# A relational graph layer with its edges packed into 806 whole tiles instead of 840 padded ones, its tiles taken as 840 pairs of tile and row group

**Profile.** One profiled execution on the slowest core, in us unless ns is written; L12 is line 12 of the kernel. 1 busy time (PEld: TensorE's weight loads), 2 busy tenths in 40 slices (PEclk: granted clock), 3 DMA queues, 4 the chain that ended last, 5 costly groups with the idle time before them and its releaser, 6 DMA issues.

```text
span 4262.2 us, 55642 instructions
## 1 busy us (share of the span) xinstructions
PE 3111.2 (73%) x13926; PEld 1823.4 (43%) x13926; DVE 2434.5 (57%) x9103; ACT 857.5 (20%) x1992; POOL 2752.4 (65%) x2839
## 2 busy tenths in 40 slices
PE   7799957777677777767767677787776555556998
PEld 4455424334343344333334333344333433334776
DVE  9988855554555556555555555465554333335999
ACT  2599801001001000001001001001000000002665
POOL 0777777777777772777777777547777777772000
PEclk9899978998988998998999999899997555556999
DMA  4100013323323337223323332543333111114554
GB/s 155 44 2 2 2 45 83 77 71 80 81 71 78 82 72 176 72 71 78 83 71 76 84 72 73 74 170 78 82 71 85 53 52 53 53 53 76 186 193 140
DMA packets 377130, 343.02 MB, mean 80 GB/s; under 512 B 263666, under 2 KB 327722, under 8 KB 376712
## 3 DMA queue, kind: packets, MB, share of 16 engines
q0 software_dynamic: 90368, 165.49, 17.2%
q1 hardware_dynamic: 83112, 113.25, 7.9%
q10 hardware_dynamic: 203360, 60.73, 5.9%
HBM read 232.12 MB, written 107.13 MB: 80 GB/s over the span
## 4 chain that ended last, share of the span: by engine, by line
POOL 62%; issue 20%; PE 9%; DVE 5%; DMA 2%; ACT 1%; SPq 0%; POOLq 0%; DVEq 0%; ACTq 0%
POOL region L817 54%; POOL scattered_edges L800 8%; PE ps L958 2%; PE ps L929 2%; PE ps L986 2%; DMA region<-x_of_type,arrays 1%; DVE region L340 1%; DVE region L608 1%; PE ps L919 1%; PE ps L961 1%; DVE region L580 0%; ACT ps L1037 0%; PE ps L908 0%; ACT region L1048 0%; DVE arrays L368 0%
## 5 line engine op out<-in xcount | busy, mean ns | idle before, releaser
L817 POOL DMA_INDIRECT region<-x_of_type,arrays x2520 | 2415.3, 958 | 914.4 <-issue 764.0
L908 PE MATMUL ps<-oh,region 128*128 128x102 f32 x5040 | 1269.4, 342 | 708.8 <-DMA region<-x_of_type,arrays 690.5
L441 DVE TENSOR_SCALAR oh<-iota_w,arrays 128x102 f32<-128x102 f32 x2528 | 729.4, 294 | 1698.0 <-PE ps L908 1695.7
L919 PE MATMUL ps<-region 128*128 128x510 f16 x4200 | 1405.9, 411 | 343.9 <-issue 196.2
L908 PEld LDWEIGHTS ps<-oh,region 128*128 128x128 f32 x5040 | 1001.4, 228 | 1450.2 <-DMA region<-x_of_type,arrays 1273.1
L919 PEld LDWEIGHTS ps<-region 128*128 128x128 f16 x4200 | 434.9, 113 | 548.6 <-issue 526.1
L505 DVE TENSOR_TENSOR region<-region,ps 128x102 f32 x2520 | 647.9, 257 | 4.3 <-issue 3.6
L1048 ACT COPY region<-ps 128x510 f32<-128x510 f32 x155 | 89.8, 579 | 2477.6 <-PE ps L919 2477.2
L800 POOL DMA_INDIRECT scattered_edges<-region x304 | 332.7, 1095 | 207.2 <-DVE ends L398 109.4
L887 PE MATMUL ps<-region 128*128 128x420 f16 x2016 | 361.3, 341 | 23.2 <-ACT region L1025 23.2
L1025 ACT ACTIVATE region<-region 128x128 f16<-128x128 f16 x1008 | 348.6, 393 | 36.7 <-DVE region L418 26.9
(11 more groups left out here) (173 smaller groups left out, 1482.2 us busy)
## 6 DMA issues: line engine op xcount, KB each, us to landing
region<-x_of_type,arrays POOLq DMA_INDIRECT x2520, 2.5
edge_counts<-region ACTq DMA_DIRECT2D x155, 255.0 KB
arrays<-edge_counts SPq DMA_DIRECT2D x40, 960.0 KB, 4.9
x_of_type<-region SPq DMA_DIRECT2D x50, 576.0 KB, 3.6
edge_absent<-region ACTq DMA_DIRECT2D x155, 127.5 KB
region<-edge_absent SPq DMA_DIRECT2D x40, 480.0 KB, 4.1
x_of_type<-x0st SPq DMA_DIRECT2D x51, 192.0 KB, 1.8
scattered_edges<-region POOLq DMA_INDIRECT x304, 2.3
```

The source lines that it names most:

```text
L441: ins = nc_.tensor_scalar(oh[:, t % U, 0:RB], iota_r, rowf[:, t % NT:t % NT + 1], None, ALU.is_equal)
L817: pool.indirect_dma_start(out=grow[:, t % GR, :], out_offset=None, in_=xt, in_offset=bass.IndirectOffsetOnAxis(ap=gix[:, t:t + 1], axis=0) ...
L908: mm = pe.matmul(ps[:, 6 + n % 2, t * RB:(t + 1) * RB], grow[:, u % GR, :], oh[:, u % U, 0:RB], start=True, stop=True)
L919: mm = pe.matmul(ps[:, c, 0:CW], cl[:, q % CR, c * P:(c + 1) * P], cr[:, q % CR, :], start=False, stop=False, skip_group_check=True)
```

**Old kernel.**

- median of 3 runs: 4265.5 us (4264.33 to 4266.9)
- profiled execution: 4263.91 us, its span 4262.2 us
- granted TensorE clock, mean: 0.861 of full speed
- TensorE busy (PE / weight loads PEld): 3111.2 us, 73% / 1823.4 us, 43%
- VectorE (DVE) busy: 2434.5 us, 57%
- ScalarE (ACT) busy: 857.5 us, 20%
- GpSimd (POOL) busy: 2752.4 us, 65%
- chain of work that ended last: POOL 62%, issue 20%, PE 9%, DVE 5%, DMA 2%, ACT 1%

**Task.**

```python
def reference(x, src, dst, edge_type_9, L0_gnn_weights, L0_gnn_biases, L1_gnn_beta):
    # x (3125, 128) f32; src, dst (103125,) i32 with dst sorted; edge_type (103125,) in 0..8
    # weights (3, 9, 128, 128), biases (3, 9, 128)
    # edge_index = [src, dst]: sums go to row src, values come from row dst
    out = x
    for l in range(3):
        X = einsum('ne,ref->rnf', out, weights[l])
        msg = X[edge_type, dst] + biases[l][edge_type]
        hidden = segment_sum(msg, src, num_segments=3125)
        out = relu(hidden) if l + 1 < 3 else hidden
    x = layernorm(x + out)
    # then one attention layer over the same edges and a self loop per node:
    #   alpha = beta * cosine(x[row], x[col]), softmax over the edges of a row, weighted sum of x[col]
    return layernorm(x + attention(x, edge_index))
```

**Modification.** The edges are now placed without holes between groups: 806 tiles (`GT`) are gathered per layer instead of 840. A tile in which one group ends and the next begins is used twice, once for each group: TensorE goes over 840 pairs (`NT`) of tile and group, and the one-hot of a pair masks the edges of the other group. The gathered tile's slot, in a ring of 62, is read into a register of TensorE's queue, eight pairs at a time, and so is the tile up to which the gathers must have landed; the SyncE queue counts the landed gathers in order in one semaphore. Operands are swapped: the one-hot (102 columns) is stationary and the gathered tile (128 columns) moves, so that sums have nodes in the partitions (`hn`, 102 x 31 x 128) and are turned by 31 transposes behind each layer. The tables of the pairs are made ahead of the first gather: 20 small steps of VectorE among its one-hots of the sort, and after the sort seven transposes, copies and matmuls on TensorE and ScalarE that pick each tile's 128 rows out of the pairs. The counts' matmuls now wait once for all five banks, and their registers are read five at a time.

```diff
-GR = 24
+GR = 62
 BODY = 24
+PAIRS = 8
...
-    KW = NT + GR
-    RINGS = GR // SLOTS
+    KW = NT + BODY
+    GT = -(-E // P)
+    LAP = MB - 1
...
+        def slots_at(k):
+
+            return nc.values_load_multi_w_load_instructions(
+                slot_at[0:1, bass.ds(k * PAIRS, PAIRS)], engines=[mybir.EngineType.PE], min_val=0, max_val=(GR - 1) * D,
...
# VectorE: the sums, with nodes in the partitions
-                    h = hA[:, bass.ds(bs[t], RB)]
-                    nc_.tensor_tensor(h, h, ps[:, 6 + n % 2, t * RB:(t + 1) * RB], ALU.add).then_inc(s_add, 1)
+                    h = hn[0:RB, bass.ds(bs[t], D)]
+                    nc_.tensor_tensor(h, h, ps[0:RB, 6 + n % 2, t * D:(t + 1) * D], ALU.add).then_inc(s_add, 1)
+
+            def take_turned(l, n, relu):
+                lo, hi = SLOTS * n * RB, min(SLOTS * n + SLOTS, MB) * RB
+                dve.wait_ge(s_tn, HN * (l - 1) + n + 1)
+                if relu:
+                    nc_.tensor_scalar(hB[:, lo:hi], ps[:, 5 + n % XB, 0:hi - lo], 0.0, None, ALU.max).then_inc(s_feat, 1)
...
-                    dve.wait_ge(s_add, NT * l + 2 * SLOTS)
-                    for n in range(XN):
-                        nc_.tensor_scalar(hB[:, n * XU * P:(n + 1) * XU * P], hA[:, n * XU * P:(n + 1) * XU * P], 0.0,
-                                          None, ALU.max).then_inc(s_feat, 1)
-                    dve.wait_ge(s_feat, XN * l)
+                    for n in range(HN):
+                        take_turned(l, n, True)
...
# VectorE: the tables, between the sort's one-hots (plan: 20 steps) and after the sort
+                if t % 8 == 4 and t // 8 in MIDWAY:
+                    plan(MIDWAY.index(t // 8))
...
+            dve.wait_ge(s_pt, 1)
+            nc_.tensor_scalar(gix[:, 0:512], ps[:, 4, 0:512], -1.0, 0.0, ALU.add, ALU.max)
+            step(nc_.tensor_scalar(gix[:, 512:GT], ps[:, 5, 0:GT - 512], -1.0, 0.0, ALU.add, ALU.max), "rows")
...
# SyncE
+            def pass_on(l):
+                for t in range(GT):
+                    sp.wait_ge(s_g[t % GR], 16 * (ROUNDS * l + t // GR + 1))
+                    sp.sem_inc(s_seq, 1)
...
# GpSimd
-                for t in range(NT):
-                    n = NT * l + t
-                    if t % SLOTS == 0 and n >= GR:
-                        pool.wait_ge(s_used, n // SLOTS - RINGS + 1)
+                for t in range(GT):
+                    last = t + SLOTS - 1 - GR + LAP
+                    if t % SLOTS == 0 and t + SLOTS - 1 >= GR:
+                        pool.wait_ge(s_used, NT // SLOTS * l + last // SLOTS + 1)
                     pool.indirect_dma_start(
-                        out=grow[:, t % GR, :], out_offset=None, in_=xt,
+                        out=grow[:, t % GR * D:(t % GR + 1) * D], out_offset=None, in_=xt,
                         in_offset=bass.IndirectOffsetOnAxis(ap=gix[:, t:t + 1], axis=0),
                     ).then_inc(s_g[t % GR], 16)
...
# TensorE: behind the sort, and over the pairs
+            for c in range(TC):
+                w = min(P, NT - P * c)
+                mm = pe.transpose(ps[0:w, 6 + c // 4, c % 4 * P:(c % 4 + 1) * P], wide[:, P * c:P * c + w], ident[:, :])
...
+                        mm = pe.matmul(ps[:, 4 + lo // 512, lo % 512:lo % 512 + hi - lo], wordt[0:w, P * c:P * c + P],
+                                       pick[0:w, c, lo - SLO[c]:hi - SLO[c]], start=False, stop=False,
+                                       skip_group_check=True)
...
-                    pe.wait_ge(s_g[u % GR], i * (16 * BODY // GR) + 16 * ((first + u) // GR + 1))
+                    if u % PAIRS == 0:
+                        at = slots_at((i * BODY + u) // PAIRS)
+                        due = values_of(pe, tile_due, (i * BODY + u) // PAIRS, GT, PAIRS // SLOTS, 1)
                     if t == 0:
+                        reg_wait(pe, s_seq, due[u % PAIRS // SLOTS] + GT * l)
...
-                    mm = pe.matmul(ps[:, 6 + n % 2, t * RB:(t + 1) * RB], grow[:, u % GR, :], oh[:, u % U, 0:RB],
+                    mm = pe.matmul(ps[0:RB, 6 + n % 2, t * D:(t + 1) * D], oh[:, u % U, 0:RB], grow[:, bass.ds(at[u % PAIRS], D)],
                                    start=True, stop=True)
...
-                            ready = values_of(pe, b7, k, CG * (MB - 1) + 1, 1)[0]
+                            if q % CR == 0:
+                                ready = values_of(pe, b7, k // CR, CG * (MB - 1) + 1, CR)
                             pe.wait_ge(s_co, k + 1)
-                        if c % 2 == 0:
-                            reg_wait(pe, s_cz, ready + min(c + 1, CG - 1))
+                            reg_wait(pe, s_cz, ready[q % CR] + (CG - 1))
...
+            def turn_sums(l):
+                pe.wait_ge(s_add, NT * l + 2 * SLOTS)
+                for n in range(HN):
...
+                    for t in range(min(SLOTS, MB - SLOTS * n)):
+                        b = SLOTS * n + t
+                        mm = pe.transpose(ps[:, 5 + n % XB, t * RB:(t + 1) * RB], hn[0:RB, b * D:(b + 1) * D],
+                                          ident[0:RB, 0:RB])
+                    mm.then_inc(s_tn, 1)
```

More of the change, by code:

```diff
@@ L61, in gnn_program @@
     TURNS = NT // BODY
-    KW = NT + GR
-    RINGS = GR // SLOTS
+    KW = NT + BODY
+    GT = -(-E // P)
+    LAP = MB - 1
+    ROUNDS = GT // GR
+    assert GT + LAP <= NT and ROUNDS * GR == GT and GR >= LAP + BODY and NT % PAIRS == 0 and PAIRS % SLOTS == 0
+    SLOT_SHIFT = 16
+    SLOT_MUL = -(-(1 << SLOT_SHIFT) // GR)
+    assert GT * SLOT_MUL < 1 << 24 and all(t * SLOT_MUL >> SLOT_SHIFT == t // GR for t in range(GT))
+    HN = -(-MB // SLOTS)
+    TC = -(-NT // P)
+    PW = P + 32
+    SLO = [max(0, P * c - 32) for c in range(TC)]
+    SHI = [min(GT, P * c + P) for c in range(TC)]
+    assert LAP <= 32
     CP = 304
@@ L78, in gnn_program @@
     assert CP <= REST and EP % U == 0 and U == 2 * KR and HW <= 512 and NT <= 1 << DIGIT
-    assert BODY == GR and GR % U == 0 and BODY % U == 0 and U == 2 * SLOTS and ET <= KW and NT % SLOTS == 0
+    assert BODY % PAIRS == 0 and BODY % U == 0 and U == 2 * SLOTS and ET <= KW and NT % SLOTS == 0
     assert R * NP < 1 << ROW_BIT and RB <= P and ROW_BIT + 7 <= 2 * DIGIT and NB % JB == 0 and PAD_ROW <= NP
@@ L93, in gnn_program @@
     CW = JB * RB
-    assert CG <= 8 - XB and CW <= 512 and SLOTS * RB <= 512
+    assert CG <= 8 - XB and CW <= 512 and SLOTS * D <= 512
     CB = 10
@@ L154, in gnn_program @@
         sm = sb("sm", [P, 11, NK])
-        smi = sb("smi", [P, 2, NK], I32)
+        smi = sb("smi", [P, 3, NK], I32)
+        number = sb("number", [P, TC])
+        tilecol = sb("tilecol", [P, TC])
+        shiftcol = sb("shiftcol", [P, 1])
         stats = sb("stats", [P, NB, 6])
@@ L189, in gnn_program @@
         used[0] = 0
-        grow = part(GR * D).rearrange("p (u d) -> p u d", u=GR)
-        used[0] = max(GR * D, NP)
-        hA = part(NP)
+        hn = part(MB * D)
+        grow = part(GR * D)
+        pick = grow[:, 0:TC * PW].rearrange("p (c g) -> p c g", c=TC)
+        wordt = grow[:, TC * PW:TC * (PW + P)]
+        assert TC * (PW + P) <= GR * D and used[0] <= NK * ET // 2
         xst = part(XU * RF).rearrange("p (u w) -> p u w", u=XU)
+        gpair = xst.rearrange("p u w -> p (u w)")[:, 0:NT].bitcast(I32)
         cl = part(CR * CG * P // 2, F16).rearrange("p (u w) -> p u w", u=CR)
@@ L200, in gnn_program @@
         unit = part(NP).rearrange("p (b d) -> p b d", b=NB)
-        used[0] = max(GR * D, NP) + NP
+        hA = part(NP)
         ring = part(RING * SC).rearrange("p (u w) -> p u w", u=RING)
@@ L210, in gnn_program @@
         ltri = oh[:, 0, :]
+        shiftw = oh[:, 1, :]
+        spots = x0st[:, :, :].rearrange("p u w -> p (u w)").bitcast(I32)
+        slot_at, tile_due = spots[:, 0:NT], spots[:, NT:NT + NT // SLOTS]
         spare = oh[:, 2:8, :].rearrange("p u d -> p (u d)")
@@ L236, in gnn_program @@
         s_feat = sem("s_feat")
+        s_tn = sem("s_tn")
         s_xm = sem("s_xm")
@@ L240, in gnn_program @@
         s_g = [sem(f"s_g{u}") for u in range(GR)]
+        s_seq = sem("s_seq")
+        s_wt = sem("s_wt")
+        s_wc = sem("s_wc")
+        s_pt = sem("s_pt")
         s_oh = sem("s_oh")
@@ L283, in sums_at @@
             return nc.values_load_multi_w_load_instructions(
-                blkt[0:1, bass.ds(k * SLOTS, SLOTS)], engines=[mybir.EngineType.DVE], min_val=0, max_val=(MB - 1) * RB,
-                skip_runtime_bounds_check_because="blkt holds RB times a group from 0 to MB - 1, made in this program")[1]
+                blkt[0:1, bass.ds(k * SLOTS, SLOTS)], engines=[mybir.EngineType.DVE], min_val=0, max_val=(MB - 1) * D,
+                skip_runtime_bounds_check_because="blkt holds D times a group from 0 to MB - 1, made in this program")[1]
+        def slots_at(k):
+            return nc.values_load_multi_w_load_instructions(
+                slot_at[0:1, bass.ds(k * PAIRS, PAIRS)], engines=[mybir.EngineType.PE], min_val=0, max_val=(GR - 1) * D,
```

(151 more changed lines are left out.)

2 lines of the change are left out of this document (added).

**Forecast.** GpSimd's queue of gathers was taken to bound the kernel. 4265 - 128 (fewer gathers) + 10 (row picking) + 25 (turning sums) = 4172 us, with a few for stalls 4176 us, between 4145 and 4235.

**Effect.** Run time went down by 0.83%.

The changed kernel takes 4229.05 us (median of 8 runs, 4221.22 to 4234.94) against 4264.48 us for the kernel before in the same comparison (4261.0 to 4266.9): the ratio is 0.9917, with a 95% interval of 0.9906 to 0.9928, 35 us less. The profiled execution has a span of 4226.5 us against 4262.2 us. The forecast was 4176 us.

What follows compares the result with a forecast made beforehand.

Steps and rivals of the forecast that it cites:

- GpSimd's queue of gathers sets the pace: Where the change acts, GpSimd's issuing of 2520 gathers sets the time; it waited for TensorE only 3.0 us in all.
- The larger ring: Ring of slots for gathered tiles: by itself brings nothing, since GpSimd hardly waited for a slot.
- 34 fewer gathers a layer save 128 us: Gathers of three layers: 3 x 34 x 1.26 = 128 us saved, all on the path that sets the end.
- a gather costs 1.26 us whatever the other engines do: GpSimd's queue: 0.96 us a gather plus 0.30 us between gathers, about 1,060 us for a layer's 840.
- What is added before the first gather, put at 10 us: Between last scatter and first gather: transposes, copies and matmuls picking the tiles' rows add 10 us.
- The 16 us that the prediction took for this stretch: Kernel before, last scatter to first gather: 16 us passed, read from the profile, before the added row picking.
- What turning the sums adds, put at 25 us: Behind each of three layers: turning 31 blocks takes about 10 us in place of a shorter ReLU, 25 us in all.
- the two terms, 35 us in the forecast: Row picking before the first gather, 10 us, and turning the sums behind the layers, 25 us.
- TensorE stays below 1.21 us a pair: TensorE must do 840 pairs in the time of 806 gathers, 1.21 us a pair; expected near 0.9 us.
- The feared side: TensorE's register reads and waits lift a pair to 1.31 us or more, ending near 4425 us; chance of slower 0.10.

**Why the prediction was wrong, though it had the direction.**

The forecast was 4176 us, 89 us less than before, between 4145 and 4235 us; the kernel took 4229.1 us, 35 us less.

**The main cause of the outcome.** The change moved the sums' nodes into the partitions, so that VectorE's add covers 102 partitions in place of 128. Such adds, within unbroken runs of VectorE's small operations, hold GpSimd's gathers up: their mean rose from 958 to 997 ns, and 235 took more than 1100 ns where 10 had. That gave back 91 us of the 127 us that 102 fewer gathers saved. It is shown by four runs: with the add widened to 128 partitions (the full-height add; the matmul that feeds it is widened too) the changed kernel took 4130.1 us in place of 4229.1 us; the kernel before, with its add alone cut to 102 partitions, took 4354.2 us against 4267.4 us; with its add made longer (128 columns) at full height it took 4273.2 us; and in the changed kernel an add shortened to 102 columns, still over 102 partitions, gained nothing (4233.4 us).

**That GpSimd's queue of gathers sets the pace: right.** It waited for TensorE for 19.2 us in all after the change, and for 3.0 us before. In the stretch without the counts' work (the f16 matmuls for the attention layer's edge counts and VectorE's f16 one-hots for them) both kernels issue 320 or 321 gathers in 400 us. The larger ring brought nothing to be seen, as was said; no run changes it alone.

**That 34 fewer gathers a layer save 128 us: right in itself.** 102 gathers at 0.944 + 0.305 us are 127.4 us. With the full-height add the time that gathers take above 944 ns is 10.6 us below that of the kernel before (27.5 against 38.1 us), and the profiled span falls by 138.0 us (4262.2 to 4124.2 us), the median by 137 us (4267.4 to 4130.1 us).

**That a gather costs 1.26 us whatever the other engines do: wrong, and the step that failed.** The prediction took a mean of the kernel before as a constant, and put at nothing what the new add would do to it; a gather of the changed kernel costs 1.30 us (0.997 + 0.305). The row of the gathers before gave the warning: minimum 940 and median 944 ns, but maximum 1427 ns, and with the mean of 958 ns 38 us in all above 944 ns. Where no VectorE operation overlaps a gather it takes 944 ns in the mean after the change too (1033 gathers, 962 ns at most), and nearly all of the time above 944 ns lies in the 1385 that VectorE overlaps (1037 ns in the mean). The Trainium skill says on the page "SBUF — State Buffer", section "Who interferes with whom", that VectorE in a two-port mode, which `tensor_scalar` can enter, and GpSimd fully block one another. The trace agrees in that the long gathers lie where VectorE overlaps; whether the one-hots, which are `tensor_scalar` operations, ran in such a mode no run here shows. The same section says that a VectorE instruction with at most one SBUF input, outside those modes, does not contend. The add has one input in SBUF and one in PSUM, and yet its partition count alone moves the kernel before by 87 us. Here the measurement decides: such an add can at least decide how long GpSimd is held up in a run of such operations.

**What is added before the first gather, put at 10 us: too large.** From the start of the last scatter to the first gather it took 14.1 us in place of 9.7 us, 4.4 us more. (The 16 us that the prediction took for this stretch begin at a scatter with five more behind it; the sum does not use them.) The last scatter started 7.0 us earlier, which was not foreseen, so that the first gather starts 2.6 us sooner.

**What turning the sums adds, put at 25 us: too large.** From the end of a layer's last add to VectorE's first operation behind the turning or the ReLU it took 5.6, 7.0 and 6.5 us in place of 2.2, 2.4 and 1.3 us, 13.2 us more in all. Against that, the last add followed the last gather's start by 12.8, 12.3 and 8.8 us in place of 14.9, 15.7 and 12.8 us, 9.4 us less; this was not foreseen either. In the end the gaps between the layers grew by 1.5 us together, and the stretch behind the last gather by 1.2 us. So the two terms, 35 us in the forecast, cost 17.6 us, and 16.4 us of gains that nobody had forecast hid nearly all of it. That was luck, and it hid more than a third of the other error: 4265 - 127 + 0 + 91 = 4229 us.

**That TensorE stays below 1.21 us a pair: right as far as the waits show.** The feared side, in which register reads lift it to 1.31 us and the time to 4425 us, did not come. Reading registers for four pairs at a time in place of eight changed nothing (4229.3 us). TensorE still waited 474.9 us for gathers to be passed on. The mean granted clock fell from 0.861 to 0.818, at no cost to be seen: with the full-height add it was 0.825, and that kernel saved all that its fewer gathers promised.

**What stays open.** Why an add over 102 partitions keeps GpSimd out where one over 128 lets it in, at equal times of all VectorE's operations, is not shown by any run; nor is which count between 102 and 128, or which start partition, would do, nor whether the f16 one-hots themselves or only the longer runs that they make are needed for it. What the longer runs of VectorE's operations (22 back to back) cost was not parted either; with the full-height add they stayed (120 of them), and the time above 944 ns was 27.5 us, below that of the kernel before. Why the last scatter started earlier, and why the last add followed the last gather sooner, was not tested.

**What to carry to other kernels.**

Where GpSimd's DMA issues set the pace, read the spread of one issue (minimum, median, mean, maximum) before counting them. Here the mean above the median was time lost beside VectorE, and it grew when a VectorE operation changed shape, though that operation itself took no longer for its fewer partitions. When a layout leaves some partitions idle, try small VectorE operations over all 128 partitions beside such issues, even if nothing reads the rest: here that was worth 99 us, nearly three times what the whole change had brought. And compare issues in a stretch with and without the suspected work; that parts a slower issue from a longer wait at once.

**What the hardware showed unexpectedly.**

- A VectorE add of one SBUF and one PSUM operand took the same time over 102 and 128 partitions (256 to 257 ns at 102 columns, 281 to 283 ns at 128 columns). But in runs with `tensor_scalar` operations the 102-partition form made gathers issued by GpSimd take up to 1.55 us instead of 0.944 us, and their mean rise: 997 ns against 955 ns in the changed kernel, 996 ns against 958 ns in the kernel before.
- The opposite case, VectorE giving way, is seen too: in the changed kernel the f16 one-hot of 640 columns (L531) takes 0.38 us at the median, but each of the 20 that began 0.48 to 0.59 us behind the start of a gather of 0.940 to 0.947 us took 0.50 to 0.61 us, and ended 0.15 us behind the gather's end.
